# Attention on eight cores: key products by a table, last outputs in one bank, part of the last layer's weights split

**Profiler page.** How to read it: one execution, slowest core, us unless ns; L and a number is a source line. 1 busy time by engine, 2 the same in 40 slices (tenths; PEclk the granted TensorE clock), 3 DMA queues, 4 the chain that set the end, 5 groups by cost and what they waited for, 6 DMA issues and landing times.

```text
span 211.9 us, 5166 instructions; the slowest of 8 cores (210.5 to 211.9 us)
## 1 busy us (share of the span) xinstructions
PE 199.7 (94%) x1339; PEld 178.5 (84%) x1339; DVE 133.4 (63%) x327; ACT 123.9 (58%) x294; POOL 88.1 (42%) x138
## 2 busy tenths in 40 slices
PE   6998969999999999999998988999999999999895
PEld 5657758999999998989996766999998989989683
DVE  0047677889866667577626577898875747863410
ACT  2155636687755666777844336678683748563351
POOL 1106793645634383736861123275562422520100
PEclk9999999999989999999999999999999999999999
DMA  4998881129771927335430013846753303030000
GB/s 106 315 292 277 210 342 41 49 50 283 254 216 41 225 76 186 100 100 161 126 114 0 3 51 45 246 124 135 211 161 106 99 0 105 0 99 3 0 0 28
DMA packets 11611, 26.38 MB, mean 125 GB/s; under 512 B 1440, under 2 KB 6320, under 8 KB 11584
## 3 DMA queue, kind: packets, MB, share of 16 engines
q1 hardware_dynamic: 11584, 26.05, 43.2%
HBM read 25.90 MB, written 0.15 MB: 123 GB/s over the span
## 4 chain that ended last, share of the span: by engine, by line
PE 87%; DVE 5%; issue 3%; ACT 3%; POOL 1%; DVEq 0%; ACTq 0%; POOLq 0%
PE cmix_ps L1119 21%; PE scores_ps L954 19%; PE x_bank L960 8%; PE pT_ps L1080 6%; PE q_bank L954 6%; PE pT_ps L954 5%; PE g_ps L960 4%; PE scores_ps L1196 2%; PE g_ps L954 2%; PE scores_ps L960 2%; PE pT_ps L1100 2%; PE pT_ps L1300 2%; PE q_bank L989 2%; PE cmix_ps L954 2%; PE cmix_ps L1131 1%
## 5 line engine op out<-in xcount | busy, mean ns | idle before, releaser
L1119 PE MATMUL cmix_ps<-probsT,c_parts 128*128 128x256 f32 x360 | 47.1, 286 | 0.0
L1119 PEld LDWEIGHTS cmix_ps<-probsT,c_parts 128*128 128x128 f32 x360 | 44.5, 191 | 0.2
L386 POOL TENSOR_TENSOR w_kq_parts<-raw_kq,w_kq_parts 128x256 fp32r<-128x256 f32 x42 | 30.2, 746 | 30.6 <-ACT w_kq_parts L472 23.2
L509 ACT ACTIVATE probs<-scores_ps,softmax_stats 128x512 f32<-128x512 f32 x33 | 22.7, 692 | 14.8 <-DVE softmax_stats L734 12.4
L386 POOL TENSOR_TENSOR w_o_parts<-raw_vo,w_o_parts 128x256 fp32r<-128x256 f32 x32 | 23.1, 743 | 18.7 <-ACT w_o_parts L472 18.7
L725 DVE TENSOR_REDUCE softmax_stats<-scores_ps 128x1 f32<-128x512 f32 x33 | 22.6, 685 | 8.6 <-PE scores_ps L954 8.1
L761 DVE TENSOR_TENSOR probsT<-pT_ps,probsT 128x512 fp32r<-128x512 f32 x30 | 19.3, 685 | 11.2 <-ACT probsT L529 10.8
L400 POOL TENSOR_TENSOR bias_products<-q_rows,pair_rows_sb 128x256 f32<-128x256 f32 x16 | 12.1, 756 | 24.2 <-DVE q_rows L700 22.2
L408 POOL TENSOR_SCALAR spread<-ones,softmax_stats 128x128 f32<-128x128 f32 x32 | 16.2, 516 | 12.0 <-DVE softmax_stats L747 7.3
L954 PE MATMUL scores_ps<-cT_parts,gS 128*128 128x512 f32 x84 | 20.7, 396 | 0.0
L529 ACT ACTIVATE probsT<-pT_ps 128x512 fp32r<-128x512 f32 x30 | 16.3, 595 | 6.9 <-PE pT_ps L1080 6.3
(11 more groups left out here) (176 smaller groups left out, 363.9 us busy)
## 6 DMA issues: line engine op xcount, KB each, us to landing
raw_vo<-weights SPq DMA_DIRECT2D x19, 512.0 KB, 5.2
raw_kq<-weights SPq DMA_DIRECT2D x18, 512.0 KB, 7.3
pair_rows_sb<-query_rows SPq DMA_DIRECT2D x16, 128.0 KB, 4.1
pair_rows_sb<-key_shift_rows SPq DMA_DIRECT2D x16, 128.0 KB, 5.7
raw_kq<-first_weights SPq DMA_DIRECT2D x2, 256.0 KB, 3.7
cT_raw<-cT SPq DMA_DIRECT2D x1, 512.0 KB, 6.6
c_raw<-c_rows SPq DMA_DIRECT2D x1, 512.0 KB, 7.9
stage_bias<-stage_bias_rows SPq DMA_DIRECT2D x3, 128.0 KB, 6.0
```

Source lines behind the costliest of these rows:

```text
L386: ins = nc.gpsimd.tensor_tensor(wS[half][:, n % SLOTS[half], LO, to], raw[half][:, n % RAW_SLOTS[half], at], wS[half][:, n % SLOTS[half], ...
L509: nc.scalar.activation(probs[:, h], scores_ps[:, h], ACT.Exp, bias=shift[:, n % 2, h:h + 1], scale=SCALE if n else SCALE0, accum_out=z[:, ...
L1119: ins = nc.tensor.matmul(cmix_ps[:, j], cS[:, s, c, j * P:(j + 1) * P], probsT[:, part, c], start=(c == 0 and (part, s) == (HI, LO)), stop ...
```

**Starting point.**

| | before |
|---|---|
| median of 3 executions | 213.24 us (lowest 213.11) |
| profiled execution, its own time | 213.4 us |
| span of its slowest core | 211.9 us (all cores 210.5 to 211.9) |
| TensorE (PE) busy | 199.7 us, 94% |
| VectorE (DVE) busy | 133.4 us, 63% |
| ScalarE (ACT) busy | 123.9 us, 58% |
| GpSimd (POOL) busy | 88.1 us, 42% |
| share of the chain that ended last | PE 87%, DVE 5%, issue 3%, ACT 3%, POOL 1% |

**Reference program.**

```python
B, LQ, T, D, H, K, F = 4, 256, 512, 256, 16, 128, 1024
x = x + alpha * (softmax((x @ w_q.T) @ (c @ w_k.T).T / sqrt(D)) @ (c @ w_v.T)) @ w_o.T
for layer in (1, 2):
    h = layer_norm(x) * scale + offset
    q = (h @ wq + bq).reshape(b, LQ, H, K)
    k = concat((c @ wk + bk).reshape(b, T, H, K), bias_k)
    v = concat((c @ wv + bv).reshape(b, T, H, K), bias_v)
    p = softmax(einsum("bqhk,bthk->bhqt", q, k) / sqrt(K))
    x = x + einsum("bhqt,bthk->bqhk", p, v).reshape(b, LQ, H * K) @ wo + bo
h = layer_norm(x) * scale + offset
out = x + gelu(h @ w_fc1 + b_fc1) @ w_fc2 + b_fc2
```

**Patch.** The order of the key products, and of the two halves of their evacuation, stands in three tables, one for each engine, with places named after what comes before them; the keys' banks are dealt anew, with one more bank (`O`, two of the transposes' four). At a layer's start the queries of the second pair come ahead of the first pair's scores. The outputs of the last three pairs go into one bank of their own, the last two of them in full float32 from the sum itself. Six of the eight down chunks of the GELU layer are multiplied in parts, with the weights split on ScalarE and GpSimd and the activations on VectorE. The layer norm subtracts the mean before the reciprocal root is there. The first layer's stage bias, and GpSimd's split of the second pair's output weights, come behind the first softmax. The useless products at the end are ten instead of fourteen.

```diff
-S0, S1, G, Q, C, X = range(6)
-KEY_BANKS = ((S1, S0, G, C, S1, C, X, G), (Q, G, Q, S0, S1, G, C, S0, X, G))
-OUT_KEYS, RSTD_KEYS, LN_KEYS = ((), (3,)), ((), (4,)), ((0,), (5,))
-ROW_KEYS, QUERY_KEYS, LATE_KEYS, SHIFT_KEYS = ((1,), (6,)), ((2,), ()), ((3, 4), (7,)), ((5,), ())
+S0, S1, G, Q, C, X, O = range(7)
+KEY_BANKS = ((S1, C, G, O, S0, C, X, G), (S1, S0, Q, S0, S1, G, C, X, G, X))
+PE_KEYS = (dict(mix=(0,), out=(1, 2), ln=(3,), q1=(4,), t1=(5,), t2=(6, 7)),
+           dict(s8=(0, 1), x8=(2,), out=(3, 4), ln=(5,), q1=(6,), t1=(7,), t2=(8, 9)))
+ACT_KEYS = (dict(xn=(0, 1, 2), h=(3,), q1=(4, 5), q2=(6,), e2=(7,)),
+           dict(s8=(0, 1), x8=(2,), h=(3, 4, 5), q1=(6, 7), q2=(8, 9)))
+DVE_KEYS = (dict(var=(0,), h=(1,), rows1=(2, 3), lo1=(4,), lo2=(5,), p1=(6,), p2=(7,)),
+           dict(s8=(0, 1), x8=(2,), rows1=(3, 4), lo1=(5, 6, 7), n2=(8,), p1=(9,)))
+DOWN_SPLIT = 6
+DOWN_BEHIND = 4
+DOWN_COLUMNS = (HALF, DOWN_SPLIT * D - HALF)
-START_FILL, QUERY_FILL, G_FILL, MIX_FILL, OUT_FILL, KEY_FILL = 11, 2, 1, 2, 1, (1, 0, 0, 2, 0, 5, 4, 2)
+START_FILL, QUERY_FILL, G_FILL, MIX_FILL, KEY_FILL = 12, 2, 1, 2, dict(out=8, ln=2)
...
+        def mix_sum_of(n):
+            return last_mix_sum[:, n - LAST + 1] if n >= LAST - 1 else mix_sum[:]
...
+        def out_of(n):
+            return last_out_ps if n >= LAST - 2 else out_ps
...
+        down_parts = [wS[0][:, 2], wS[0][:, 3]]
+        down_raw = [raw[half][:, DOWN_BLOCK % RAW_SLOTS[half]] for half in range(2)]
...
+            def down_weights_lo(half):
+                pool.wait_ge(down_hi, half + 1)
+                for at in range(0, DOWN_COLUMNS[half], D):
+                    ins = nc.gpsimd.tensor_tensor(down_parts[half][:, LO, at:at + D], down_raw[half][:, at:at + D],
+                                                  down_parts[half][:, HI, at:at + D].bitcast(F32), ALU.subtract)
+                ins.then_inc(down_lo, 1)
...
                 for a in range(PAIRS):
                     n = n0 + a
+                    spread_weights(n)
+                    if n == 1:
+                        split_lo(n0 - 1 + AHEAD[1], 1)
...
+                    for half in range(2):
+                        down_weights_lo(half)
...
+            def down_weights_hi(half):
+                raw_waits(act, DOWN_BLOCK, half)
+                act.wait_ge(q_done, LAST + 1)
+                cols = DOWN_COLUMNS[half]
+                nc.scalar.activation(down_parts[half][:, HI, 0:cols], down_raw[half][:, 0:cols], ACT.Copy).then_inc(down_hi, 1)
...
+            def key_work(l, place):
+                for k in ACT_KEYS[l].get(place, ()):
+                    keys_hi(l, k)
...
-                behind = 2 * KEY_PAIRS[l] - KEYS_BEHIND_LN[l]
-                for k in (behind, behind + 1):
-                    keys_hi(l, k)
+                key_work(l, "q1")
                 if l == 0:
                     split_hi(1, 1)
+                queries_hi(n0 + 1)
                 exps(n0, 0)
+                key_work(l, "e1")
+                bias_exps(n0)
                 exps(n0, 1)
-                queries_hi(n0 + 1)
-                bias_exps(n0)
-                for k in range(behind + 2, 2 * KEY_PAIRS[l]):
-                    keys_hi(l, k)
+                key_work(l, "q2")
...
+                    if n == LAST - 1:
+                        down_weights_hi(0)
...
                     nc.scalar.activation(warm[:], ones[:, 0:1], ACT.Gelu)
+                    down_weights_hi(1)
...
             def mix_whole(n):
-                if n > 1:
+                if 1 < n < LAST - 1:
                     dve.wait_ge(x_lo, n - 1)
                 dve.wait_ge(v_add_done, n)
                 dve.wait_ge(x_done, n)
-                nc.vector.tensor_tensor(mix_sum[:], x_of(n), v_add_of(n), ALU.add).then_inc(mix_full, 1)
+                nc.vector.tensor_tensor(mix_sum_of(n), x_of(n), v_add_of(n), ALU.add).then_inc(mix_full, 1)
...
-                rows = out_ps if k else x[:]
+                rows = out_of(k * PAIRS) if k else x[:]
                 link(nc.vector.bn_stats(bn[:], rows))
                 link(nc.vector.bn_aggr(mv[:], bn[:]))
                 nc.vector.tensor_scalar(var[:], mv[:, 1:2], EPS, None, ALU.add).then_inc(var_ready, 1)
-                keys_meanwhile(RSTD_KEYS)
+                nc.vector.tensor_scalar(xn[:], rows, mv[:, 0:1], None, ALU.subtract).then_inc(x_centred, 1)
+                key_work(k, "var")
+                dve.wait_ge(x_centred, k + 1)
+                dve.wait_ge(rstd_ready, k + 1)
+                nc.vector.tensor_scalar(xn[:], xn[:], rstd[:], None, ALU.mult).then_inc(xn_ready, 1)
                 if k == 0:
                     first_keys_parts_lo(3)
-                dve.wait_ge(rstd_ready, k + 1)
-                nc.vector.tensor_scalar(xn[:], rows, mv[:, 0:1], rstd[:], ALU.subtract, ALU.mult).then_inc(xn_ready, 1)
-                keys_meanwhile(LN_KEYS)
                 dve.wait_ge(lnT_done, k + 1)
                 if k == LAYERS:
                     nc.vector.tensor_scalar(h_full[:, 1], lnT_ps[1], ln_vec(k, 0, 1), ln_vec(k, 1, 1), ALU.mult, ALU.add).then_inc(h_full_ready, 1)
...
             def add_stage_bias(k):
                 dve.wait_ge(d_rows, 16 * (k + 1))
                 if k:
...
                 else:
+                    dve.wait_ge(x_added, 2)
                     nc.vector.tensor_tensor(x[:], x[:], stage_bias[:], ALU.add).then_inc(stage_bias_used, 1)
                     dve.wait_ge(stage_bias_used, 1)
...
                 n0 = first_pair(l)
-                for k in ROW_KEYS[l]:
-                    keys_lo(l, k)
                 query_rows(n0)
-                for k in QUERY_KEYS[l]:
-                    keys_lo(l, k)
+                key_work(l, "rows1")
                 if l == 0:
                     first_keys_parts_lo(4)
                 queries_lo(n0)
-                for k in LATE_KEYS[l]:
-                    keys_lo(l, k)
+                key_work(l, "lo1")
                 bias_logits(n0)
-                for h in range(2):
-                    maximum(n0, h)
-                for h in range(2):
-                    shift_of(n0, h)
                 query_rows(n0 + 1)
-                add_stage_bias(l)
-                for k in SHIFT_KEYS[l]:
-                    keys_lo(l, k)
+                key_work(l, "rows2")
+                maximum(n0, 0)
+                shift_of(n0, 0)
+                key_work(l, "m1")
+                maximum(n0, 1)
+                shift_of(n0, 1)
+                if l:
+                    add_stage_bias(l)
                 queries_lo(n0 + 1)
+                key_work(l, "lo2")
                 sums(n0)
                 bias_logits(n0 + 1)
+                key_work(l, "n2")
...
+                    if l == 0 and a == 2:
+                        add_stage_bias(0)
...
-                    if 1 <= a:
+                    if 1 <= a and n <= LAST:
                         mix_whole(n - 1)
+                    if n == LAST:
+                        mix_whole(n)
...
             add_stage_bias(LAYERS)
-            dve.wait_ge(x_added, LAST)
+            for f in range(DOWN_SPLIT):
+                dve.wait_ge(gelu_done, f + 1)
+                nc.vector.tensor_copy(gelu_parts[:, HI, f], gelu_full[:, f]).then_inc(gelu_hi, 1)
+                dve.wait_ge(gelu_hi, f + 1)
+                nc.vector.tensor_tensor(gelu_parts[:, LO, f], gelu_full[:, f], gelu_parts[:, HI, f].bitcast(F32), ALU.subtract).then_inc(gelu_lo, 1)
+            dve.wait_ge(x_added, LAST - 1)
             dve.wait_ge(down_done, 1)
             nc.vector.tensor_tensor(result[:], out_ps, x[:], ALU.add).then_inc(result_ready, 1)
...
             def last_mix():
                 pe.wait_ge(c_copied, LAST - 1)
                 for j in range(DC):
+                    if j:
+                        spread_transposes(LAST)
...
             def head_outputs(n):
                 raw_waits(pe, n, 1)
                 if n == LAST:
-                    pe.wait_ge(exp_done, heads_before(LAST + 1))
+                    pe.wait_ge(t_lo, 2 * LAST + TC - 2)
                     pe.wait_ge(last_c_copied, 1)
                 elif n > 1:
...
             def residual(n):
-                pe.wait_ge(x_added, min(n, LAST - 1))
-                pe.wait_ge(t_lo, 2 * n if n < LAST - 1 else 2 * LAST + TC - 2)
-                nc.tensor.matmul(out_ps, ident[:], x[:], start=True, stop=False)
+                if n == LAST - 2:
+                    pe.wait_ge(x_added, LAST - 2)
+                    pe.wait_ge(exp_done, heads_before(LAST) + 1)
+                else:
+                    pe.wait_ge(x_added, n)
+                    pe.wait_ge(t_lo, 2 * n)
+                nc.tensor.matmul(out_of(n), ident[:], x[:], start=True, stop=False)
             def attention_out(n):
-                if n in (first_pair(1) - 1, LAST - 1):
+                begun = n in (first_pair(1) - 1, LAST - 2)
+                if begun:
                     residual(n)
                 pe.wait_ge(w_lo[1], n)
```

(151 more changed lines are left out.)

62 lines of the change are left out of this document (29 added, 33 removed).

**Predicted.** TensorE was taken to bound the kernel, with gains where layers begin and behind the last pair. Terms of 2.2, 2.5, 1.1, 0.2 and 0.5 us sum to 6.5 us; less half a microsecond, 207.2 us, range 204.6 to 210.8 us.

**After the run.** Faster: a run takes 3.3% less time than it did.

The changed kernel takes 206.06 us (median of 4 executions, 205.76 to 206.26), against 213.18 us before: a ratio of 0.9668 (95% interval 0.9648 to 0.9688), 7.1 us faster. The forecast was 207.2 us.

A forecast was written before the change was run, and what follows sets the result against it.

The forecast's parts named there:

- 2.2 and 2.5 us: Starts of the first and second layer: expected gains from keys' new banks and order, together about TensorE's idle time there.
- The way in which the change could have failed: Layer starts and tail: softmax chain and extra splits set the pace, 211.5 us, no change; chance of within 2%: 0.26.
- Last outputs from the sum itself: Tail: rounding and remainder leave the chain, against somewhat longer full float32 products; 1.1 us gained.
- Centring ahead of the reciprocal root: Layer norm in the tail: subtracting the mean before the root is there brings some 0.2 us.
- Six down chunks in three passes: GELU layer's down products: 0.36 us each split instead of 0.44 us in float32, together 0.5 us gained.
- the two key products: Said to stand behind the second layer's last attention output, instead of one; part of the 2.5 us at the second start.
- GpSimd's split and the stage bias leave the first softmax: First layer's start: both named as moved out of the first softmax, with no size of their own.
- The half microsecond taken off for new waits of key remainders: Reserve subtracted from the 6.5 us sum, for new waits of VectorE's key remainders.
- The terms for layers and tail: Sum of the expected gains at both layer starts and in the tail: 6.5 us, before the reserve.

**Why the prediction was right, and where it missed.**

The main cause of the 7.1 us is that TensorE idles much less where a layer begins: of the gain between marks, 2.27 us fall between the first stage's mix and pair 1's transposes and 2.65 us between pair 7's and pair 9's, and the idle time around the two starts went from 2.1 and 2.6 us to 0.9 and 0.3 us; besides, a key product of 1.4 us moved out of the first of these stretches to the time ahead of the first stage's output, where TensorE had idled or done useless products. The prediction took 2.2 and 2.5 us from there, about all the idle time of the two stretches; that 1.2 us of it remain and the sum is met all the same is in part luck. It took them as one sum; the runs, each with one thing put back, tell what carries it. By the mark of the result, the old deal of banks costs 1.4 us (1.1 us beyond a first stage that came later in that execution, ahead of every key), the queries behind the scores again 2.2 us (1.8 us beyond that), one key instead of two behind the last output of layer 1 1.3 us (1.2 us), the first key behind the first stage's output 0.7 us. That their sum, 4.7 to 4.8 us, comes near the 4.9 us of the two starts is no proof that the prices are separate, since each is measured with the others in place: the new deal lends the first scores' bank to key 4, and it is the queries ahead of the scores that cover the time until that bank is free. The way in which the change could have failed, the softmax of the first pairs or the added splits in the tail setting the pace, did not come about: among TensorE's waits of 0.2 us and more in the changed kernel there is none for those probabilities or for the split down weights.

- The tail was sized rightly, as far as the trace shows; no run undid it. Last outputs from the sum itself, without rounding and remainder: 1.1 us forecast, 1.01 us between the marks. Centring ahead of the reciprocal root: 0.2 us forecast, 0.20 us. Six down chunks in three passes: 0.5 us forecast, 0.46 us; a chunk takes 0.36 us in the chain instead of 0.44 us.
- A slip: the two key products stand behind the first layer's last attention output, where the second layer begins, and not behind the second layer's, as the prediction has it. The size it took was for the right place.
- Missed: the start of the kernel. The sum began at the first layer, although the diff also gives the useless products at the start another operand. GpSimd fills one column of it by 1.16 us, VectorE had filled 128x512 elements by 1.72 us, and with the new one the first product that counts starts 0.54 us earlier. With the old operand and count put back the kernel took 206.64 us, 0.6 us more, in one execution, and in another the result came 0.96 us later on the mean of six cores. The size is rough: in six kernels with the new start that product came at 5.90 to 6.30 us on the mean of the cores, in two with the old one at 6.52 and 6.63 us. My own theory ahead of that run, that a wait for a weight's transfer swallows this lead, fell too.
- Undersized: "GpSimd's split and the stage bias leave the first softmax" had no term in the sum. With both put back the kernel took 207.3 us, 1.2 us more: VectorE's scaling of the first probabilities then runs beside GpSimd's split and takes 1.52 us instead of 0.89 us, and VectorE's addition of the stage bias ahead of it takes 0.86 us beside that split instead of 0.41 us. In the kernel before, the split came at other times and the scaling took 0.88 us; so, as I read it, the move wins little against that kernel, it keeps the shorter start from running into the split. That was not tried on the kernel before, nor which of the two moves weighs more.
- The half microsecond taken off for new waits of key remainders was not needed. No new wait for one showed. A new wait for the remainder of the first pair's queries did, 0.5 to 0.6 us on two of the eight cores, where VectorE's weight split ahead of it runs beside GpSimd's and takes 1.0 to 1.1 us instead of 0.68 us; it lies inside the 2.27 us.

The terms for layers and tail (6.5 us) and the start (0.7 us) make 7.2 us; 7.1 us were measured in the times, 7.4 us in the spans. The forecast of 207.2 us was 1.1 us too high for the start it left out and the reserve it took.

**What to carry to other kernels.**

Read the idle time of the busiest engine by stage: here it stood in two places, and a new order of the products and a new deal of their buffers took most of it. When products are moved to fill such a gap, look up for every borrowed buffer who frees it and when, and put what needs none of it in between. And when a chain gets shorter, look at what the other engines do at its new time: work that was harmless before can run into it.

**What the runs showed of the hardware.**

VectorE's scaling of 128x512 float32 values from SBUF to SBUF, 0.49 us alone (median of 32), takes up to 0.95 us beside GpSimd's subtraction of two SBUF operands, and VectorE's sum of two SBUF operands 0.86 us instead of 0.41 us; GpSimd's two pieces take 1.60 to 1.63 us there and 1.42 to 1.44 us elsewhere (on the cores shown). The Trainium skill, page "SBUF — State Buffer", section "Who interferes with whom", says that an operation of VectorE with two SBUF inputs contends with one of GpSimd that reads SBUF, and that when VectorE is in a two-port mode, which `tensor_scalar` can enter, the one that issues first has the ports they share for its whole instruction and the other waits. The trace agrees in kind, as each engine is slower beside the other. VectorE's second scaling ends 0.3 us after GpSimd's pieces, though alone it takes 0.49 us, so by these records it was not held for the whole of them.

At the start the useless products (128x512) follow one another, after the first, every 0.43 us, the 1.2 GHz level, and later every 0.22 us, the 2.4 GHz level, with the profile's granted clock at 1.00 throughout. On the two slowest cores (before, then changed), eleven and twelve of them:

```profile
1.87 5.03 PE L1196 MATMUL scores_ps<-probsT 128*128 128x512 f32 x11 [1.87 <-DVE probsT L833]
```

```profile
1.30 4.51 PE L1257 MATMUL scores_ps<-fill 128*128 128x512 f32 x12 [1.30 <-POOL fill L386]
```

So one product more took half a microsecond less: in the changed kernel the spacing on that core is 0.22 us from the ninth product on, at 4.77 us, and in the kernel before all eleven on the core shown keep the slow one. Of the eight cores, the rate rose within these products on seven in the changed kernel (at 4.3 to 5.7 us) and on two in the kernel before (at 5.0 and 5.3 us). The Trainium skill, page "TensorE: Matmul & The Clock Gate", section "What's actually happening", says that the clock is held at half until activity lifts it, and that the moment differs from run to run. The trace agrees: on the eight cores the first product that counts starts at 5.56 to 6.39 us in the changed kernel and at 6.04 to 6.71 us before.
